# Graph attention in a fused network: attention weights as the moving operand in groups of columns, values beside ones as the stationary one, and 128-row score products

**Profile.** The page is one execution under the profiler, slowest core; times in us unless marked ns, Lnnn a source line. Parts: engine busy times, 40 slices in busy tenths (PEclk is TensorE's granted clock), DMA queues, the critical chain, the costliest instruction groups (busy, mean ns, idle before and its releaser), DMA issues.

```text
span 741.6 us, 10903 instructions
## 1 busy us (share of the span) xinstructions
PE 653.0 (88%) x3673; PEld 523.2 (71%) x3673; DVE 400.2 (54%) x997; ACT 254.0 (34%) x452; POOL 135.3 (18%) x206
## 2 busy tenths in 40 slices
PE   4979738899979999799999799997299889899996
PEld 3939627657765778558865699997047558699996
DVE  5969795843346343456556422223735728567663
ACT  1030104555436555454431023332010240355662
POOL 2040370200000000001010345552100102211110
PEclk9999969999999999899999599999599999899999
DMA  7400000220000600010043189991500000112201
GB/s 201 147 2 0 1 0 0 86 71 1 1 1 0 184 0 0 0 58 1 1 155 93 43 270 357 358 355 51 154 1 0 1 0 2 43 43 86 71 14 35
DMA packets 42055, 53.52 MB, mean 72 GB/s; under 512 B 6693, under 2 KB 32754, under 8 KB 41897
## 3 DMA queue, kind: packets, MB, share of 16 engines
q1 hardware_dynamic: 39362, 46.45, 19.9%
q0 software_dynamic: 2400, 6.56, 2.5%
q10 hardware_dynamic: 260, 0.09, 0.1%
HBM read 48.53 MB, written 4.56 MB: 72 GB/s over the span
## 4 chain that ended last, share of the span: by engine, by line
PE 76%; DVE 15%; ACT 3%; DMA 2%; issue 2%; POOL 0%; DVEq 0%; SPq 0%; ACTq 0%
PE ps L1463 9%; PE ps L1714 8%; PE ps L1318 8%; PE ps L1571 6%; PE ps L1580 6%; PE ps L1442 5%; PE ps L1452 5%; PE ps L1727 4%; PE ps L1441 4%; PE ps L1311 4%; PE ps L1422 4%; PE ps L1304 3%; PE ps L1622 3%; PE ps L1405 2%; DVE oh_src L748 1%
## 5 line engine op out<-in xcount | busy, mean ns | idle before, releaser
L917 DVE CUSTOM_DVE_ANT_0 big<-ps,logc 125x628 f32<-125x628 f32 x60 | 48.7, 812 | 92.4 <-PE ps L1442 92.4
L1318 PE MATMUL ps<-oh_src,oh_dst 125*125 125x314 bf16 x425 | 66.6, 323 | 25.5 <-DVE oh_dst L750 25.5
L1318 PEld LDWEIGHTS ps<-oh_src,oh_dst 125*125 125x125 bf16 x425 | 62.1, 150 | 29.6 <-DVE oh_dst L750 14.5
L575 ACT ACTIVATE big<-big,gneg 125x628 f32<-125x628 f32 x60 | 49.2, 819 | 92.6 <-POOL gneg L438 92.6
L1463 PE MATMUL ps<-vs,big 125*125 125x64 f32 x600 | 77.2, 276 | 0.0
L1463 PEld LDWEIGHTS ps<-vs,big 125*125 125x125 f32 x600 | 69.9, 188 | 7.8 <-ACT big L582 6.3
L613 ACT ACTIVATE big<-ps,b_moe 128x128 f32<-128x128 f32 x100 | 28.6, 368 | 77.6 <-PE ps L1571 77.6
L1082 DVE COPY big<-ps 128x256 f32<-128x256 f32 x25 | 10.6, 425 | 72.5 <-PE ps L1580 56.5
L1441 PE MATMUL ps<-parts 128*125 128x314 f32 x120 | 49.5, 412 | 0.0
L438 POOL TENSOR_TENSOR gneg<-gmax,minus_one 125x1 f32<-125x1 f32 x60 | 13.8, 229 | 194.2 <-DVE gmax L917 194.2
L1442 PE MATMUL ps<-parts 64*125 64x314 f32 x120 | 48.5, 404 | 0.0
(11 more groups left out here) (346 smaller groups left out, 1220.0 us busy)
## 6 DMA issues: line engine op xcount, KB each, us to landing
ring<-in_moe_w SPq DMA_DIRECT2D x18, 512.0 KB, 5.5
spare<-in_moe_w SPq DMA_DIRECT2D x16, 512.0 KB, 5.8
ring<-in_ffn_w SPq DMA_DIRECT2D x24, 256.0 KB, 3.2
gw<-in_moe_w SPq DMA_DIRECT2D x8, 512.0 KB, 5.5
gw<-in_gw SPq DMA_DIRECT2D x3, 1024.0 KB
rows<-in_rows SPq DMA_DIRECT2D x1, 2375.0 KB
logc<-in_moe_w SPq DMA_DIRECT2D x4, 512.0 KB
big<-in_moe_w SPq DMA_DIRECT2D x4, 512.0 KB
```

The costliest lines, as they stand in the source:

```text
L575: act.activation(probs[n % 3], probs[n % 3], ACT.Exp, bias=gneg[:, n:n + 1], accum_out=gden[:, n:n + 1]).then_inc(S("g_exp"), 1)
L917: dve.tensor_tensor_reduce(out=halves(probs[n % 3]), in0=pair(2 * (n % 2), TP), in1=halves(logc[:, n % NT, :]), scale=0.125, scalar=-3.0e3 ...
L1318: ins = mm(ps[0:TP, t, 0:HALF], oh_dst[:, u, t * TP:(t + 1) * TP], oh_src[:, u, 0:HALF], start=first, stop=last, skip_group_check=not (fir ...
```

**Old kernel.**

| | before |
|---|---|
| median of 3 runs (lowest to highest) | 739.9 us (736.81 to 742.07) |
| the profiled execution's own time; its span | 743.66 us; 741.6 us |
| TensorE matmul busy | 653.0 us, 88% |
| TensorE weight load busy | 523.2 us, 71% |
| VectorE, ScalarE, GpSimd busy | 400.2, 254.0, 135.3 us |
| TensorE busy from 190 to 210 us (in a layer's steps), of 20.00 us | 20.00 us, granted clock 1.00 |
| VectorE and ScalarE busy in the same 20 us | 7.51 and 10.43 us |
| weight loads of the 64-row score products (L1442), 120: busy; idle before them | 21.6 us; 20.4 us, put down to issue |
| share of TensorE in the chain that ended last | 76% |

**Task.**

```python
def _transformer_conv(x, src, dst, Wq, bq, Wk, bk, Wv, bv, Ws, bs):
    q = (x @ Wq + bq).reshape(N, H, Dh)
    k = (x @ Wk + bk).reshape(N, H, Dh)
    v = (x @ Wv + bv).reshape(N, H, Dh)
    score = jnp.einsum('ehd,ehd->eh', q[dst], k[src]) / np.sqrt(Dh)
    m = jax.ops.segment_max(score, dst, num_segments=N)
    ex = jnp.exp(score - m[dst])
    denom = jax.ops.segment_sum(ex, dst, num_segments=N)
    msg = (ex / denom[dst])[:, :, None] * v[src]
    out = jax.ops.segment_sum(msg, dst, num_segments=N)
    return out.reshape(N, H * Dh) + x @ Ws + bs
...
for i in range(L):
    x = _transformer_conv(x, src, dst, Wq[i], bq[i], Wk[i], bk[i], Wv[i], bv[i], Ws[i], bs[i])
    if i < L - 1:
        x = jax.nn.relu(_batch_norm(x, bn_gamma[i], bn_beta[i]))
```

**Modification.** The score products' second half, with the remainder of k, gets 128 rows instead of 64: each head has its own remainder tile, and GpSimd zeroes the other 64 rows once. The values are stored as 64 columns of v, 64 of ones, 64 of v, for each pair of heads, and a 125x128 slice of that is the stationary operand; the turned weights of three tiles (375 columns) or two (250) move. The product comes out transposed, with the head's sums of weights on the other 64 partitions. VectorE divides by those and adds the skip product, which is now also computed transposed. Exponentials are no longer summed, the maximum is taken negated (a minimum) and GpSimd's negation goes. The result needs no transposes between layers; the last layer's is turned back. The next layer's first projections begin on the first half of the features. The layer loop is unrolled. In the routing of the first expert mixture, 20 one-hot operations become four broadcast ones.

```diff
+DEN_MIN = 1.0e-30
+V_PLACE = [(2, 0), (2, D), (3, 0), (3, D), (4, 0)]
+COLS_A = 3 * TP
+REGIONS = [(0, 375), (375, 500), (500, 625)]
+SUMS = {0: (6, 0), 375: (7, 375), 500: (3, 500)}
...
+        v_ones = vs_all[0:TP, 0:NT * 384].rearrange("p (t m n) -> p t m n", t=NT, m=NC2)
+        v_only = v_ones.rearrange("p t m (a n) -> p t m a n", a=3)[:, :, :, 0:3:2, :]
...
+        probs_TA = big2[0:TP, 0:NT * COLS_A].rearrange("p (s n) -> p s n", s=NT)
+        probs_TB = big2[0:TP, NT * COLS_A:NT * N].rearrange("p (s n) -> p s n", s=NT)
...
+            for h in range(GH):
+                other = slice(64 - 64 * (h % 2), 128 - 64 * (h % 2))
+                pool.memset(k_lo[h][other].bitcast(F32), 0.0).then_inc(S("k_lo_padded"), 1)
+                pool.wait_ge(S("k_lo_padded"), h + 1)
...
+                    act.wait_ge(S("g_max"), i * STEPS + n + 1)
+                    act.activation(probs[n % 3], probs[n % 3], ACT.Exp, bias=gneg[:, n:n + 1], scale=-1.0)\
+                        .then_inc(S("g_exp"), 1)
...
+            def skip_out(i, m):
+                act.wait_ge(S("g_skip_done"), i * NC2 + m + 1)
+                act.activation(halves(conv_T[:, m, :]), pair(6), ACT.Identity, bias=skip_cols[:, i, m:m + 1])\
+                    .then_inc(S("g_skip"), 1)
...
-                    tt(att[:], ps[0:TP, 6 + h % 2, 0:NT * 64].rearrange("p (t n) -> p t n", t=NT),
-                       grec[:, z].unsqueeze(2).broadcast_to([TP, NT, 64]), ALU.mult).then_inc(S("g_head"), 1)
-                    dve.wait_ge(S("g_head"), i * GH + h + 1)
-                    tt(h_R[:, :, h * 64:(h + 1) * 64], att[:], vs[:, :, D + h * 64:D + (h + 1) * 64], ALU.add)\
-                        .then_inc(S("g_out"), 1)
-                    dve.wait_ge(S("g_out"), i * GH + h + 1)
...
+            def head_cols_out(i, h, a, b, weighed):
+
+                m, z, other = h // 2, slice(64 * (h % 2), 64 * (h % 2) + 64), slice(64 - 64 * (h % 2), 128 - 64 * (h % 2))
+                bank, at = SUMS[a]
+                den, cols_in = head_den[z, 0:b - a], slice(a - at, b - at)
+                dve.wait_ge(S("g_weighed"), i * WEIGHED + weighed)
+                if i * OUTS + weighed > 1:
+                    dve.wait_ge(S("g_out"), i * OUTS + weighed - 1)
+                own.link(tsc(den, ps[other, bank, cols_in], DEN_MIN, None, ALU.max))
+                own.link(dve.reciprocal(den, den))
+                own.link(tt(den, ps[z, bank, cols_in], den, ALU.mult))
+                dve.wait_ge(S("g_skip"), i * NC2 + m + 1)
+                tt(conv_T[z, m, a:b], den, conv_T[z, m, a:b], ALU.add).then_inc(S("g_out"), 1)
+
...
                     dve.tensor_tensor_reduce(out=halves(probs[n % 3]), in0=pair(2 * (n % 2), TP),
-                                             in1=halves(logc[:, n % NT, :]), scale=0.125, scalar=-3.0e38,
-                                             op0=ALU.add, op1=ALU.max, accum_out=gmax[:, n:n + 1])\
+                                             in1=halves(logc[:, n % NT, :]), scale=-0.125, scalar=NO_EDGE,
+                                             op0=ALU.add, op1=ALU.min, accum_out=gneg[:, n:n + 1])\
                         .then_inc(S("g_max"), 1)
-                    if n < 2:
...
+                    h, t = divmod(n, NT)
+                    if t == 2 and h:
+                        head_cols_out(i, h - 1, 0, COLS_A, 2 * h - 1)
+                    if t == 0 and h >= 2:
+                        head_cols_out(i, h - 2, COLS_A, N, 2 * h - 2)
...
             own.link(dve.tensor_copy(slot[:, 1:3, :], slot_i[:, 1:3, :]))
-            for k in range(2 * NT):
-                tsc(tile_hot[:, k, :], tile_ids[:], slot[:, 1, k:k + 1], choice_ids[:, k:k + 1], ALU.is_equal, ALU.mult)
-                tsc(row_hot[:, k, :], row_ids[:], slot[:, 2, k:k + 1], None, ALU.is_equal).then_inc(S("hot_ready"), 1)
...
+            own.link(tt(tile_hot, tile_ids[:].unsqueeze(1).broadcast_to([TP, 2 * NT, MT]),
+                        slot[:, 1, :].unsqueeze(2).broadcast_to([TP, 2 * NT, MT]), ALU.is_equal))
+            tt(tile_hot, tile_hot, choice_ids[:].unsqueeze(2).broadcast_to([TP, 2 * NT, MT]), ALU.mult)\
+                .then_inc(S("tile_hot_ready"), 1)
+            for k in range(2):
+                z = slice(k * NT, (k + 1) * NT)
+                tt(row_hot[:, z, :], row_ids[:].unsqueeze(1).broadcast_to([TP, NT, SLOT]),
+                   slot[:, 2, z].unsqueeze(2).broadcast_to([TP, NT, SLOT]), ALU.is_equal).then_inc(S("hot_ready"), 1)
...
+            def skip(i, m):
+                if m:
+                    pe.wait_ge(S("g_skip"), i * NC2 + m)
+                else:
+                    pe.wait_ge(S("g_k_lo"), i * GH + GH)
+                proj_T(m * 128, 6, 3, 0)
+                proj_T(m * 128, 6, 3, 1).then_inc(S("g_skip_done"), 1)
...
                         cols_b = slice(b * HALF, (b + 1) * HALF)
                         dst = ps[0:TP, 2 * (n % 2) + b, 0:HALF]
                         mm(dst, q_parts[h][:, rows_t], k_parts[h][:, cols_b], start=True, stop=False)
-                        last = mm(dst, q_parts[h][z, rows_t], k_lo[h // 2][z, cols_b], start=False, stop=True)
+                        last = mm(dst, q_parts[h][:, rows_t], k_lo[h][:, cols_b], start=False, stop=True)
                     last.then_inc(S("g_scores"), 1)
...
+                def weigh(h, a, b, sources):
+
+                    m, e = divmod(h, 2)
+                    bank, at = SUMS[a]
+                    cols_T = probs_TA[:, :, a:b] if a < COLS_A else probs_TB[:, :, a - COLS_A:b - COLS_A]
+                    for s in sources:
+                        if s == 0:
+                            pe.wait_ge(S("g_probs_T"), i * STEPS + h * NT + b // TP)
+                            if h == 0:
+                                pe.wait_ge(S("g_skip"), i * NC2 + NC2)
+                            else:
+                                pe.wait_ge(S("g_out"), i * OUTS + (2 * h - 1 if a < COLS_A else 2 * h))
+                        last = mm(ps[:, bank, a - at:b - at], v_ones[:, s, m, e * 64:e * 64 + 128], cols_T[:, s, :],
+                                  start=(s == 0), stop=(s == NT - 1))
+                    if sources[-1] == NT - 1:
+                        last.then_inc(S("g_weighed"), 1)
...
-                    last.then_inc(S("g_pv"), 1)
...
+                    if h and t == 0:
+                        weigh(h - 1, 0, COLS_A, [4])
                     turn_probs(n)
                     if n + 2 < STEPS:
                         scores(n + 2)
-                    if n:
-                        weigh(n - 1)
-                if not last_layer:
-                    pe.wait_ge(S("g_max"), i * STEPS + STEPS - 1)
-                    turn_heads(0)
-                weigh(STEPS - 1)
-                if last_layer:
-                    return
-                turn_heads(1)
-                project(i + 1, False)
-
-            project(0, True)
-            with pe.Fori(0, GL - 1) as i:
-                attention(i, False)
-            attention(GL - 1, True)
+                    if n == 1:
+                        skip(i, 1)
+                    if h and t < 3:
+                        weigh(h - 1, COLS_A, N, ([0], [1, 2], [3, 4])[t])
+                    if h < GH - 1 and t >= 3:
+                        weigh(h, 0, COLS_A, ([0, 1], [2, 3])[t - 3])
+                    if n == STEPS - 2:
+                        weigh(h, 0, COLS_A, [0, 1, 2])
+                    if n == STEPS - 1:
+                        weigh(h, 0, COLS_A, [3, 4])
+                        weigh(h, COLS_A, 4 * TP, range(NT))
```

More of the change, by code:

```diff
@@ L55 @@
 GROUPS = [(0, 3), (3, NT)]
+WEIGHED = 2 * GH + 1
+OUTS = 2 * GH + 1
 READY = ["n0", "m1", "xm", "x2", "y1", "x3"]
@@ L141, in T @@
             return sb(name, [128, NC2, NP])
-        x_R, n_R, mix_R, h_R, y_R = [R(k) for k in ("x_R", "n_R", "mix_R", "h_R", "y_R")]
+        x_R, n_R, mix_R = [R(k) for k in ("x_R", "n_R", "mix_R")]
+        with nc.sbuf_tensor("conv_T", [128, NC2, NP], F32) as conv_T:
+            pass
+        h_R = R("h_R")
+        with nc.sbuf_tensor("low_parts", [128, 2, NP], F32R) as low_parts:
+            pass
+        y_R = R("y_R")
         with nc.sbuf_tensor("parts", [128, 2 * GH + 2, NP], F32R) as parts:
@@ L149, in program @@
             k_parts = [parts[:, GH + h, :] for h in range(GH)]
-            k_lo = [parts[:, 2 * GH + k, :] for k in range(2)]
+            k_lo = [parts[:, 2 * GH + k, :] for k in range(2)] + [low_parts[:, k, :] for k in range(2)]
         with nc.sbuf_tensor("spare0", [128, 4 * F0], F32) as spare0:
@@ L280, in _, with attention_weights @@
             sp.dma_start(cols[:], A["cols"]).then_inc(S("cols_loaded"), 16)
-            def attention_weights(i, first):
-                if not first:
-                    sp.wait_ge(S("g_rows_read"), i * NT)
+            def attention_weights(i):
+                if i:
+                    sp.wait_ge(S("g_v"), i * NT)
+                    sp.wait_ge(S("g_skip_done"), i * NC2)
```

(219 more changed lines are left out.)

201 lines of the change are left out of this document (57 added, 144 removed).

**Predicted.** The prediction took TensorE to bound the layers' steps. It summed 44 (steps) + 7 (boundaries) + 1 (routing) - 5 (last layer's VectorE) - 2 (turning back) = 45 us gained, so 695 us, range 678 to 717.

**After the run.** New time over old: 1.0236, so slower.

The kernel after takes 756.16 us (median of 4 runs, 754.81 to 762.3) against 740.99 us before (736.81 to 742.43): ratio 1.0236, 95% interval 1.0173 to 1.0299. The ratio goes by the means of the runs (757.79 us over five runs after, 740.30 over four before), so it is a little larger than the quotient of the medians. The kernel is slower by 15 to 17 us, where 45 us less were forecast.

What follows compares the result with a forecast made beforehand.

Steps and rivals of the forecast that it cites:

- Scores (0.33 us to 0.154 us each): Layers' steps: with 128 rows throughout, a step's four score products take 0.62 us instead of 1.32, a gain of 0.70.
- Weighing (1.09 us a step against 1.14): Layers' steps: 2 passes and 625 columns a head take 5.45 us, 1.09 a step; alone worth almost nothing.
- TensorE's whole need: Layers' steps: TensorE needs about 2.25 us a step instead of 2.98, so 60 steps gain some 44 us.
- VectorE gets about 3.5 us a head: Head outputs: VectorE's added work for sums, reciprocals and skip over hundreds of columns, about 3.5 us a head.
- the way to slower: Steps: no gain on score products, VectorE's 64-partition work delays maxima, 10 us lost, 750 us; slower given 0.02.
- Between the layers (22 us to 15): Last copy-out to first score: 22 us become about 15, some 3.5 return inside steps; 7 us gained over two boundaries.
- The tail (2 us for turning back the last layer): Behind the last layer: turning its result back costs 2 us.
- The last layer, where VectorE also norms (5 us lost): Last layer: VectorE's added work, where it also norms, may cost 5 us.
- Routing one-hots (1 us): Routing of the first expert mixture: the changed one-hot operations give 1 us.

**Why the prediction was wrong.**

**The cause of the outcome.** The kernel got slower by some 15 us because the divisions by the sums of the weights became reciprocals over whole rows of columns on VectorE. Before, a head's sums stood one in a partition, and a 125x5 reciprocal took 0.18 us. After, they stand across columns, and the 27 reciprocals, over 375, 250 or 125 columns, are busy for 50.9 us. With a multiplication in their place and nothing else changed, the kernel took 712.98 us: ratio 0.9633 to the kernel before instead of 1.0236. That is 45 us. With every reciprocal done twice it took 799.52 us, ratio 1.0809.

Where the time went is told by the profiled executions, 760.5 us of span as built and 711.2 with the multiplication. Of the 49 us between them 31 lie in the steps, 14 between the layers and 7 in the tail behind the last layer (the first exponential comes 4 us later with the multiplication, ahead of any division). The three layers' steps, first to last exponential, summed (PE is TensorE's matmul busy time), as built and with the multiplication:

```profile
sum 178.94, PE 143.58 PEld 113.84 DVE 123.22 ACT 90.08 POOL 2.64; mean PE 47.86 PEld 37.95 DVE 41.08 ACT 30.03 POOL 0.88
```

```profile
sum 148.17, PE 132.74 PEld 105.97 DVE 95.33 ACT 90.49 POOL 2.65; mean PE 44.25 PEld 35.32 DVE 31.78 ACT 30.16 POOL 0.88
```

The same products run in both. TensorE is idle for 35.4 us as built and 15.4 with the multiplication, and its products take 10.8 us longer as built, at a granted clock of 0.89 to 0.97 instead of 1.00. So two thirds of the loss in the steps are waits, and one third is the lower clock that comes with them.

**Scores (0.33 us to 0.154 us each): right.** The trace after shows 0.15 us. Padding the 64-row half to 128 rows in the kernel before, with nothing else, made 704.13 us of 738.73, a gain of 35 us; a step fell from 2.98 to 2.23 us, where 0.70 less were forecast (42 us over 60 steps). The Trainium skill, "TensorEngine Tiling (Array Packing)", section "Key Properties", says that changing the tiling mode drains TensorE; it doesn't say whether going from 128 rows to 64 in a plain product is such a change. The traces fit that reading: where rows alternate between 64 and 128, 0.15 us without a weight load pass ahead of each, and where all have 128 there is no such gap.

**Weighing (1.09 us a step against 1.14): right.** With the multiplication in the reciprocals' place, at full clock, passes of 375 columns start 0.32 us apart (six in the 1.90 us between these two lines) and most passes of 250 columns 0.21 to 0.25: 5.3 to 5.7 us a head, 1.06 to 1.14 a step.

```profile
347.86 2.06 PE L1534 MATMUL ps<-big,vs 125*128 125x375 f32 x6
349.76 0.71 PE L1519 MATMUL ps<-ident,big 125*125 125x125 f32 x5
```

TensorE's whole need was forecast well, too: it is busy for 43.7 us in the first layer's 19 steps, where 19 of 2.25 us and 3.5 us for values and skip rows are 46.3. The grouping as such gives nothing: even with the multiplication the whole change (0.9633) stays behind the padded rows alone (0.9526), by 8 us. By the two traces its steps are 16 us longer, the two stretches between layers 10 us shorter, the tail 7 us longer and the routing 4 us shorter.

**"VectorE gets about 3.5 us a head": wrong, and this is the step that failed.** A head's output takes 4.2 us for 375 columns (186.08 to 190.32 us in the trace after) and 3.1 us for 250 (196.07 to 199.14), together 7.3 us. Eight operations for 3.5 us leave some 0.4 us for each, the reciprocals among them, but these take 2.50 and 1.71. The forecast also gave VectorE's share no cost in the steps, but for the last layer's norms, and that was the second error. VectorE is never full in the steps: in a stretch of five of them (168.15 to 185.23 us) it is busy for 11.0 of 17.1 us. But the 4.2 us come in one piece ahead of a row minimum, with only two score buffers, and the exponential and the copy-out of the turned weights stand behind that minimum. TensorE waited 33.4 us before its transposes (0.9 before), and its granted clock in the windows of the steps fell from 1.00 to 0.89, 0.96 and 0.94. So the steps did not fall by 44 us; they rose by 9. No run splits the output into shorter pieces, so that the single stop matters more than the sum is read from the traces and not shown by a run.

**Its place in the sum.** The same operation was named as the way to slower, "reciprocals above all, then holds up the maxima", but priced at 10 us and tied to a failure of the scores. It needed no such failure, and cost 45 us. The price stood in the trace before. A single reciprocal of 628 columns, of the node degrees much later in the kernel, takes 4.07 us there, and one of 5 columns 0.18: 6.2 ns a column, so 2.49 us for 375 (measured: 2.50). It is too small in total for the page's list of costly groups, and the forecast didn't use it.

```profile
L1102 DVE RECIPROCAL inv_deg<-inv_deg 128x628 f32<-128x628 f32 x1 | 4.1, 4067 | 0.0
L900 DVE RECIPROCAL grec<-gden 125x5 f32<-125x5 f32 x12 | 2.2, 183 | 1.0 <-ACT big L575 1.0
```

**Between the layers (22 us to 15): half right.** From last copy-out to next first score it was 22.1 and 23.2 us before. The shortened chain is real, 17.2 us twice with the multiplication, but as built it is 21.9 and 22.1 us: three reciprocals (2.5, 0.94 and 0.94 us) follow one another in it, ahead of the last statistics, and the granted clock is 0.84 there, against 1.00 with the multiplication.

**The tail (2 us for turning back the last layer): too small.** From the last exponential to the router it grew by 13.5 us, and by 6.8 us with the multiplication; the difference is again the reciprocals, of which three (4.4 us) stand in VectorE's last outputs, 394.99 to 404.59 us in the trace after. In both kernels, products whose only use is to keep TensorE busy are queued behind the last transposes. They end after the normed rows are there: as built the rows are ready at 409.75 us and their transposes begin at 412.88, 3.1 us later. In the kernel before the gap was 0.06 us. No run leaves these products out.

```profile
404.65 0.79 PE L1546 MATMUL ps<-ident,conv_T 128*125 128x128 f32 x2 [4.77 <-DVE conv_T L945]
405.23 7.81 PE L1600 MATMUL ps<-w_g,ident 128*128 128x512 f32 x12
...
407.89 1.86 DVE L757 TENSOR_SCALAR n_R<-x_R,mv_lnm,rs_lnm 125x256 f32<-125x256 f32 x5
...
412.88 1.23 PE L1354 MATMUL ps<-ident,n_R 125*128 125x125 f32 x10
```

**The last layer, where VectorE also norms (5 us lost): too large.** Its steps took 60.1 us as built, no longer than the first layer's 60.7, and 50.2 against 48.6 with the multiplication. No run had this part alone.

**Routing one-hots (1 us): right in direction.** From the router's first product to the experts' first it was 25.4 us before and 23.6 after. No run had this part alone.

**What to carry to other kernels.**

When a layout is turned, price each operation in its new shape: here a head's reciprocal took 0.18 us on 5 columns, and 4.2 us (2.50 and 1.71) on 625. Look for the price among all groups of the trace, small ones too, for the same operation at a like size (here it stood there once, with 4.07 us for 628 columns). Long work on an engine that also feeds the bottleneck should be counted twice, in the sum and as the longest single stop against the number of buffers. A stop can cost more than its length: here a third of the loss in the steps was the lower clock. And take a bundle apart: the padding of one operand alone gained 35 us, 8 more than the whole bundle with its worst operation made cheap.

**What the runs showed of the hardware.**

VectorE's reciprocal took 0.936 us for 125 columns and 2.497 for 375, both on 64 partitions: 6.2 ns a column, where adding or multiplying two tiles took 0.29 and 0.55 us, 1.04 ns a column. The Trainium skill, "VectorE: DVE Perf Modes", section "First, the fixed hardware budget", says that the reciprocal runs as an iterative divide with a repeat count of 8. The trace agrees that it is far dearer, with a factor of 6.0 a column; the repeat count itself no run shows. The two sizes leave 0.16 us beside the columns' 6.24 ns each, and with both the 628 columns of the node degrees, on 128 partitions, come to 4.08 us, beside the 4.07 measured.

```profile
186.66 2.50 DVE L942 RECIPROCAL vs<-vs 64x375 f32<-64x375 f32 x1
...
189.78 0.55 DVE L945 TENSOR_TENSOR conv_T<-vs,conv_T 64x375 f32<-64x375 f32 x1
...
224.69 0.94 DVE L942 RECIPROCAL vs<-vs 64x125 f32<-64x125 f32 x1
...
225.98 0.29 DVE L945 TENSOR_TENSOR conv_T<-vs,conv_T 64x125 f32<-64x125 f32 x1
```

Padding with zero rows made TensorE's products cheaper: one of 314 columns with half its 128 rows zero took 0.15 us in the stream, and one with only the 64 useful rows, between 128-row ones, 0.33 us.

A wait of TensorE was paid for twice: 2.9 us without a product were followed by 4.3 us at a granted clock of 0.50, in which score products started 0.26 us apart instead of 0.15.
